# A fused Mamba-2 and MLP kernel: C.B^T kept in SBUF, f32 products in 64-column halves, new order of stages

**Profiler page.** How to read it: one execution, slowest core, us unless ns; L and a number is a source line. 1 busy time by engine, 2 the same in 40 slices (tenths; PEclk the granted TensorE clock), 3 DMA queues, 4 the chain that set the end, 5 groups by cost and what they waited for, 6 DMA issues and landing times.

```text
span 205.8 us, 3926 instructions; the slowest of 8 cores (202.1 to 205.8 us)
## 1 busy us (share of the span) xinstructions
PE 196.2 (95%) x1384; PEld 174.0 (85%) x1384; DVE 152.2 (74%) x291; ACT 164.2 (80%) x325; POOL 152.3 (74%) x146
## 2 busy tenths in 40 slices
PE   7899998999999999999998999997899999999993
PEld 6699897998999878787888898897898878798882
DVE  2657879982899998699995167955589999915503
ACT  2588564699997999999898999469489999989700
POOL 2119368769998869795898599968990979795481
PEclk9999999999999999999999999999999999999999
DMA  3899899539799999779989967087292058300001
GB/s 101 261 336 239 149 296 326 216 96 265 212 313 215 234 230 252 230 125 282 193 215 163 294 217 258 0 149 287 57 296 111 30 162 218 132 0 3 0 2 51
DMA packets 13172, 37.12 MB, mean 180 GB/s; under 512 B 1312, under 2 KB 2528, under 8 KB 12384
## 3 DMA queue, kind: packets, MB, share of 16 engines
q1 hardware_dynamic: 13152, 36.86, 65.5%
HBM read 36.53 MB, written 0.33 MB: 179 GB/s over the span
## 4 chain that ended last, share of the span: by engine, by line
PE 57%; DMA 18%; POOL 13%; DVE 4%; issue 3%; SPq 2%; ACT 1%; DVEq 0%; POOLq 0%
PE pf L666 13%; PE po L615 11%; PE ph L147 10%; PE pxy L602 10%; DMA wraw<-w_xz 6%; DMA srow<-cs_rows 6%; POOL wlo L435 5%; PE pz L147 4%; PE pxy L147 4%; DMA w1raw<-w 3%; DMA lrow<-ln_rows 3%; PE pt L585 3%; POOL w1lo L441 2%; POOL oraw L469 1%; POOL res L491 1%
## 5 line engine op out<-in xcount | busy, mean ns | idle before, releaser
L435 POOL TENSOR_TENSOR wlo<-wraw,whi 128x512 fp32r<-128x512 f32 x32 | 42.8, 1353 | 19.2 <-DVE whi L923 19.2
L666 PE MATMUL pf<-w2raw,h 128*128 128x256 f32 x192 | 44.0, 379 | 0.0
L932 DVE SCALAR_TENSOR_TENSOR xt<-pxy,par,xt 128x255 f32<-128x255 f32 (+2 forms) x96 | 38.6, 471 | 6.9 <-ACT xt L774 6.9
L666 PEld LDWEIGHTS pf<-w2raw,h 128*128 128x128 f32 x192 | 35.5, 190 | 4.3
L950 DVE TENSOR_TENSOR dec<-dec,pz 128x768 f32<-128x768 f32 x32 | 29.4, 946 | 7.6 <-ACT dec L807 7.5
L805 ACT ACTIVATE dec<-srow,tokpar 128x256 f32<-128x256 f32 x64 | 31.9, 498 | 0.9 <-POOL dec L456 0.8
L615 PE MATMUL po<-oraw,yg 128*128 128x256 f32 x128 | 30.2, 381 | 0.0
L923 DVE CAST whi<-wraw 128x1024 fp32r<-128x1024 f32 x16 | 15.8, 988 | 14.7 <-DMA wraw<-w_xz 14.0
L615 PEld LDWEIGHTS po<-oraw,yg 128*128 128x128 f32 x128 | 23.3, 189 | 3.3 <-issue 0.5
L441 POOL TENSOR_TENSOR w1lo<-w1raw,w1hi 128x1024 fp32r<-128x1024 f32 x10 | 24.6, 2462 | 1.9 <-DVE w1hi L929 1.9
L147 PE MATMUL ph<-fhi,w1hi 128*128 128x256 f32 x80 | 23.7, 296 | 1.7 <-POOL w1lo L441 1.4
(11 more groups left out here) (122 smaller groups left out, 477.2 us busy)
## 6 DMA issues: line engine op xcount, KB each, us to landing
wraw<-w_xz SPq DMA_DIRECT2D x16, 512.0 KB, 9.0
srow<-cs_rows SPq DMA_DIRECT2D x16, 512.0 KB, 7.8
w2raw<-w SPq DMA_DIRECT2D x6, 1024.0 KB, 11.1
w1raw<-w SPq DMA_DIRECT2D x10, 512.0 KB, 7.4
oraw<-w_out SPq DMA_DIRECT2D x16, 257.0 KB, 6.7
lrow<-ln_rows SPq DMA_DIRECT2D x5, 384.0 KB, 8.0
w1raw<-w SPq DMA_DIRECT2D x3, 256.0 KB, 5.7
dec<-w_bcdt SPq DMA_DIRECT2D x1, 384.0 KB, 7.2
```

The costliest lines, as they stand in the source:

```text
L435: pool.tensor_tensor(wlo[:, q % 2, part], wraw[:, q % 3, part], whi[:, q % 2, part].bitcast(F32), ALU.subtract).then_inc(w_split, 1)
L666: last = pe.matmul(pf[:, t * DM:(t + 1) * DM], h[:, j, t * P:(t + 1) * P], w2raw[:, l % 2, j, :], start=(j == t == 0), stop=(j == KH - 1), ...
L932: return dve.scalar_tensor_tensor(dst[:, k:TOK], src[:, 0:TOK - k], par[:, p0 + TAPS - 1 - k:p0 + TAPS - k], dst[:, k:TOK], ALU.mult, ALU.add)
```

**Timings so far.**

| what | value |
|---|---|
| time, median of 2 runs | 208.98 us (207.0 and 210.95) |
| profiled execution: time; span of its slowest core | 207.56 us; 205.8 us |
| spans of the 8 cores; granted TensorE clock | 202.1 to 205.8 us; 0.998 to 1.0 |
| busy: TensorE matmul, its weight load | 196.2 us (95%), 174.0 us (85%) |
| busy: VectorE, ScalarE, GpSimd | 152.2, 164.2, 152.3 us |
| chain that ended last: PE, DMA, GpSimd, VectorE | 57%, 18%, 13%, 4% |
| VectorE, decays times C.B^T (L950) | 32 operations, mean 946 ns |

**Computes.**

```python
xn = layernorm(x)                                   # x: (8, 256, 256)
# branch 1: Mamba-2, 64 heads of 64, state 128, chunks of 128 tokens
z, xbc, dt = split(xn @ W_in)                       # 256 -> 4096 + (4096 + 256) + 64
xbc = silu(causal_conv1d(xbc, conv_w) + conv_b);  dt = softplus(dt + dt_bias)
y = einsum('ign,jgn,ijh,jhp->ihp', C, B, L, dt * x) # L = exp of masked differences of cumsum(dt * A)
y = y + (what earlier chunks carry over) + D * x
yg = y * silu(z)
attn = (yg * rsqrt(mean(yg * yg) + eps) * norm_w) @ W_out   # 4096 -> 256
# branch 2: six MLP blocks 256 -> 1024 -> 256, with layernorm after the first five
for i in range(6):
    u = gelu(u @ W1[i].T + B1[i]) @ W2[i].T + B2[i] + u
    if i < 5: u = layernorm(u) * G[i] + Bn[i]
return x + attn + u
```

**Change tried.** C.B^T is computed once, into `po` before `output_rows` uses it, and ScalarE copies it to SBUF, where VectorE reads it for all pairs. The f32 products of `output_rows` and `second` go through `product`, which splits them into two halves of 64 output rows whenever the last shape that TensorE ran was that of `outputs`, and leaves them whole otherwise. VectorE adds the two halves of the squares before TensorE sums them. The last two tiles of `second` run by token half, the second half into the bank `pt`. Nearly all places in the order are new (a few lines are shown).

```diff
 PAIR_AT = {
-    "outputs": [40, 44, 45, 51, 52, 57, 58, 65, 101, 102, 108, 109, 115, 116, 125, 126],
-    "output_rows": [46, 53, 55, 56, 59, 63, 82, 87, 107, 111, 112, 114, 118, 124, 129, 131],
-    "tokens": [11, 17, 25, 33, 39, 49, 54, 62, 80, 88, 100, 103, 106, 113, 119, 121],
+    "outputs": [43, 45, 47, 50, 53, 60, 61, 66, 100, 102, 105, 109, 110, 121, 124, 126],
+    "output_rows": [46, 51, 54, 58, 59, 64, 82, 88, 106, 107, 108, 114, 122, 125, 128, 129],
+    "tokens": [11, 15, 27, 36, 39, 42, 55, 57, 78, 85, 89, 91, 94, 111, 115, 118],
...
 MLP_AT = {
-    "second0": [3, 23, 43, 72, 98, 120],
-    "second1": [4, 24, 47, 74, 99, 128],
-    "second2": [5, 26, 48, 76, 104, 130],
-    "second3": [6, 27, 50, 77, 105, 132],
+    "second0": [3, 23, 44, 71, 99, 119],
+    "second1": [5, 25, 48, 73, 101, 123],
+    "second2": [6, 26, 49, 77, 103, 131],
+    "second3": [7, 28, 52, 79, 104, 132],
...
+            width = [P]
+            def product(dst, lhs, rhs, start, stop):
+                for lo in range(0, P, width[0]):
+                    cs = slice(lo, lo + width[0])
+                    last = pe.matmul(dst[cs], lhs[:, cs], rhs, start=start, stop=stop, skip_group_check=True)
+                return last
...
             def outputs(q):
+                width[0] = HD          # every other stage but the two products sets it to P
...
             def project_z(q):
-                if q >= GROUP and q % GROUP == 0:
-                    pe.wait_ge(l_done, E * q)
...
             def output_rows(q):
-                        last = pe.matmul(po[:, t * DM:(t + 1) * DM], yg[:, q % 3, e, t * P:(t + 1) * P],
-                                         oraw[:, q % OB, e, 0:DM], start=(q == e == t == 0), ...
+                        last = product(po[:, t * DM:(t + 1) * DM], yg[:, q % 3, e, t * P:(t + 1) * P],
+                                       oraw[:, q % OB, e, 0:DM], q == e == t == 0, ...
...
             def second(l, i):
+                if l == NL - 1 and i == len(duo) - 1:
+                    pe.wait_ge(gelu_done, KH * NL)
+                    pe.wait_ge(xtok_done, NQ)
+                    for t in range(T):
+                        dst = pf[:, 0:DM] if t == 0 else pt[:, 0:DM]
+                        for j in duo[i]:
+                            last = product(dst, h[:, j, t * P:(t + 1) * P], w2raw[:, l % 2, j, :],
+                                           t == 1 and j == duo[i][0], j == KH - 1)
+                        last.then_inc(second_done, 1)
+                    return
...
-            def product_g(q):
-                pe.wait_ge(z_done, q + GROUP)
-                pe.matmul(pz[:, 0:TOK], bct[:, 0, 0:P], bct[:, 1, :], start=True, stop=True)
-                pe.matmul(pz[:, TOK:LW], bct[:, 0, P:], bct[:, 1, P:], start=True,
+            def product_g():
+                pe.wait_ge(bct_done, 1)
+                pe.wait_ge(tokraw_done, 1)
+                pe.wait_ge(relu_done, 1)
+                pe.matmul(po[:, 0:TOK], bct[:, 0, 0:P], bct[:, 1, :], start=True, stop=True)
+                pe.matmul(po[:, TOK:LW], bct[:, 0, P:], bct[:, 1, P:], start=True,
                           stop=True).then_inc(g_ready, 1)
...
             def mean_squares():
+                pe.wait_ge(folded, 1)
                 for t in range(T):
-                    for e in range(E):
-                        last = pe.matmul(pz[:, t:t + 1], sqacc[:, e, t * P:(t + 1) * P], ones[:, 0:1],
-                                         start=(e == 0), stop=(e == E - 1))
+                    last = pe.matmul(pz[:, t:t + 1], sqacc[:, 0, t * P:(t + 1) * P], ones[:, 0:1],
+                                     start=True, stop=True)
...
+            def copy_g():
+                act.wait_ge(g_ready, 1)
+                act.copy(gmat[:], po[:, 0:LW]).then_inc(g_done, 1)
...
             def times_g(q, e):
-                dve.tensor_tensor(d, d, pz[:, 0:LW].unsqueeze(1).broadcast_to([P, HPT, LW]),
+                dve.tensor_tensor(d, d, gmat[:].unsqueeze(1).broadcast_to([P, HPT, LW]),
                                   ALU.mult).then_inc(l_done, 1)
...
+            def fold_squares():
+                dve.wait_ge(sq_added, NQ)
+                dve.tensor_tensor(sqacc[:, 0], sqacc[:, 0], sqacc[:, 1], ALU.add).then_inc(folded, 1)
...
-            dve.wait_ge(second_done, KH * NL)
-            for t in range(T):
-                dve.wait_ge(part_done, t + 1)
-                dve.tensor_tensor(hid[:, t, :], pf[:, t * DM:(t + 1) * DM], u[:, t, :],
-                                  ALU.add).then_inc(rows_done, 1)
+            dve.wait_ge(part_done, T)
+            dve.wait_ge(second_done, KH * NL - 1)
+            dve.tensor_tensor(hid[:, 0, :], pf[:, 0:DM], u[:, 0, :], ALU.add).then_inc(rows_done, 1)
+            dve.tensor_tensor(u[:, 1, :], pf[:, DM:], u[:, 1, :], ALU.add).then_inc(part_done, 1)
+            dve.wait_ge(part_done, T + 1)
+            dve.wait_ge(second_done, KH * NL)
+            dve.tensor_tensor(hid[:, 1, :], pt[:, 0:DM], u[:, 1, :], ALU.add).then_inc(rows_done, 1)
```

More of the change, by code:

```diff
@@ L58 @@
[L58 to L75, removed]
@@ L76 @@
-    "load_w": [None, None, None, 2, 5, 7, 10, 9, 15, 24, 34, 41, 44, 45, 46, 51],
-    "load_o": [17, 21, 19, 25, 13, 28, 42, 37, 33, 36, 48, 49, 55, 60, 62, 64],
+    "outputs": [43, 45, 47, 50, 53, 60, 61, 66, 100, 102, 105, 109, 110, 121, 124, 126],
+    "output_rows": [46, 51, 54, 58, 59, 64, 82, 88, 106, 107, 108, 114, 122, 125, 128, 129],
+    "tokens": [11, 15, 27, 36, 39, 42, 55, 57, 78, 85, 89, 91, 94, 111, 115, 118],
+    "project_x": [1, 4, 10, 14, 20, 24, 30, 34, 65, 69, 75, 76, 81, 86, 92, 97],
@@ new lines @@
+    "project_z": [2, 8, 12, 16, 19, 29, 32, 35, 56, 63, 72, 80, 84, 87, 95, 113],
+    "conv0": [1, 2, 11, 13, 20, 24, 36, 42, 74, 76, 82, 88, 89, 98, 105, 108],
+    "silu_z": [3, 6, 10, 15, 18, 28, 32, 37, 63, 72, 78, 86, 92, 100, 113, 136],
+    "silu_x": [4, 8, 19, 29, 31, 33, 55, 56, 79, 90, 91, 94, 101, 112, 114, 124],
+    "decays0": [23, 26, 45, 47, 49, 52, 57, 61, 67, 77, 84, 110, 117, 119, 129, 133],
+    "decays1": [25, 27, 46, 48, 50, 53, 60, 66, 68, 83, 107, 111, 118, 122, 132, 134],
@@ new lines @@
+    "square": [51, 58, 62, 64, 70, 71, 87, 95, 115, 116, 120, 127, 130, 135, 137, 138],
+    "scale_o": [18, 20, 33, 39, 40, 42, 54, 59, 74, 76, 81, 86, 90, 92, 97, 99],
+    "copy_tokens": [7, 14, 35, 38, 41, 54, 59, 65, 85, 96, 97, 99, 103, 121, 125, 131],
+    "finish": [32, 38, 41, 43, 46, 53, 54, 59, 85, 89, 90, 95, 101, 103, 107, 108],
+    "w_hi": [None, None, 1, 5, 9, 13, 15, 20, 29, 33, 58, 60, 65, 68, 71, 78],
+    "taps": [2, 3, 11, 14, 16, 17, 28, 31, 62, 63, 64, 70, 76, 77, 82, 84],
@@ new lines @@
+    "mask_rows": [15, 17, 27, 30, 32, 35, 38, 41, 47, 52, 62, 77, 80, 82, 93, 94],
+    "times_g0": [22, 27, 34, 36, 39, 42, 47, 50, 66, 79, 81, 87, 92, 99, 102, 105],
+    "times_g1": [26, 30, 35, 37, 40, 45, 49, 56, 74, 80, 83, 88, 93, 100, 104, 106],
+    "add_squares": [36, 44, 45, 46, 50, 60, 70, 78, 85, 87, 91, 96, 98, 100, 101, 102],
+    "w_lo0": [None, None, 2, 5, 8, 13, 16, 22, 28, 34, 51, 56, 63, 66, 69, 75],
+    "w_lo1": [None, None, 3, 6, 9, 14, 19, 23, 31, 37, 53, 57, 64, 67, 73, 79],
@@ L78 @@
+    "load_srow": [None, None, 15, 21, 22, 24, 25, 29, 32, 34, 40, 54, 50, 58, 64, 63],
+    "load_w": [None, None, None, 2, 3, 6, 7, 13, 17, 20, 23, 36, 41, 44, 45, 51],
+    "load_o": [8, 14, 19, 26, 28, 27, 35, 39, 48, 56, 49, 47, 53, 59, 61, 60],
 }
 ONCE_AT = {
[L82 to L87, removed]
+    "silu_bc": 5,
+    "steps_by_token": 9,
+    "copy_steps": 9,
+    "store_rows": 9,
+    "step_rows": 11,
@@ L88 @@
+    "first_rows": 11,
+    "mean_squares": 130,
+    "fold_squares": 109,
+    "product_g": 31,
+    "copy_g": 30,
 }
 MLP_AT = {
[L92 to L105, removed]
-    "second0": [3, 23, 43, 72, 98, 120],
-    "second1": [4, 24, 47, 74, 99, 128],
-    "second2": [5, 26, 48, 76, 104, 130],
-    "second3": [6, 27, 50, 77, 105, 132],
-    "x_hi": [10, 33, 66, 90, 122, None],
-    "hidden0": [None, 13, 40, 70, 96, 127],
@@ L112 @@
[L112 to L120, removed]
+    "load_first0": [None, 1, 10, 33, 38, 52],
+    "load_first1": [None, 5, 12, 30, 43, 57],
+    "load_second": [None, 4, 18, 37, 42, 55],
@@ new lines @@
+    "load_rows": [None, 16, 31, 46, 62, None],
+    "inverse_deviation": [4, 21, 43, 65, 83, None],
+    "bias_rows": [1, 26, 55, 68, 89, None],
+    "residual": [12, 29, 61, 71, 95, None],
+    "w1_lo0": [None, 7, 24, 48, 58, 84],
+    "w1_lo1": [None, 10, 25, 49, 72, 88],
+    "transposes": [13, 33, 62, 83, 112, None],
+    "first0": [None, 17, 37, 67, 90, 116],
+    "first1": [None, 18, 38, 68, 93, 117],
+    "first2": [None, 21, 40, 70, 96, 120],
+    "first3": [None, 22, 41, 74, 98, 127],
@@ new lines @@
+    "second0": [3, 23, 44, 71, 99, 119],
+    "second1": [5, 25, 48, 73, 101, 123],
+    "second2": [6, 26, 49, 77, 103, 131],
+    "second3": [7, 28, 52, 79, 104, 132],
+    "x_hi": [12, 34, 69, 93, 123, None],
```

(64 more changed lines are left out.)

3 lines of the change are left out of this document (removed).

**Estimate beforehand.** TensorE, busy for 95% of the span, was taken to bound the kernel. Shape changes 1.0, halves -1.3, removed work 1.5 and order 1.5 gave 2.7 us off about 207.3: 204.5 us predicted, range 201.0 to 208.5.

**After the run.** New time over old: 1.103, so slower.

| | before | after |
|---|---|---|
| time, median | 209.61 us (10 runs, 206.94 to 223.91) | 228.45 us (11 runs, 228.13 to 230.5) |
| ratio after / before, 95% interval | | 1.103 (1.0983 to 1.1077) |
| profiled execution: time, span | 207.56, 205.8 us | 228.06, 226.3 us |
| TensorE, VectorE, GpSimd busy | 196.2, 152.2, 152.3 us | 214.9, 173.2, 172.6 us |
| granted TensorE clock, mean by core | 0.998 to 1.0 | 0.867 to 0.886 |

The change made the kernel 10% slower.

The account below looks back on a forecast made before the run.

Parts of the forecast that it names:

- VectorE's products stay at 0.95 us: VectorE's 32 products with C.B^T, now reading both operands from SBUF, were taken at 0.95 us each.
- the strongest way to the other side: VectorE's two-SBUF-operand products slow GpSimd's SBUF subtractions, waits double twice over, 212 us; slower by over 2%: chance 0.09.
- The new order gives back about 1.5 us of TensorE's waits: TensorE's waits for low parts of z weights (2.6 us) and MLP weights (1.4): about 1.5 us expected back.
- Changes of shape cost 0.19 us each: TensorE entering or leaving the 64-column shape of `outputs`: about 0.19 us per change, five changes fewer give 1.0 us.
- halves give back more than they save: Split f32 products on TensorE: twice the records give back 1.3 us, against 1.0 us saved in shape changes.
- the eleven and six that were counted: Runs of `outputs` between other shapes on TensorE: about eleven in the old order, about six in the new.
- the extra of 0.09 us per stage: Products in halves on TensorE: some 0.09 us extra for 16 records, about fifteen stages, 1.3 us given back.
- 1.5 us from the second C.B^T product, the folded squares and the last addition: Work off TensorE's stream and the end path: 0.65 us, 0.4 us and 0.42 us, together 1.5 us.

**Why the prediction was wrong.**

The prediction was 204.5 us, within 201.0 to 208.5; the kernel took 228.45 us, 10% more than before (ratio 1.103, 1.0983 to 1.1077).

**The main cause: VectorE's product with C.B^T now has both operands in SBUF, and it and GpSimd's operations block each other.** The 32 products went from 946 to 1464 ns on average, GpSimd's busy time from 152.3 to 172.6 us, and TensorE had to wait for the products. With this part of the change alone, in the old order, the kernel took 221 us (ratio 1.065, 1.0606 to 1.0696); with the operand taken away again from the complete set of operations in the old order, a scaling by a constant in its place, it took 209.65 (ratio 1.0061).

**The second cause: the granted clock of TensorE falls to 0.81 on nearly all cores.** It had fallen on 44 of 48 core pairs with the change. Before, it had on 5 of 184, though in the ten executions beside the change, whose clock by core is not on record, four took 220.0 to 223.9 us, where others with a fallen pair took 219.1 to 232.6. A core whose clock held took 218.7 us with the change, one whose clock fell 225.8, and the time is that of the slowest core: 7 us. Both the new order and the operand bring the fall. With the operand taken away the clock fell on 15 of 24 pairs in the new order and on none of 40 in the old; with all operations and the operand in the old order on 9 of 20; with C.B^T in SBUF alone on 4 of 24, one pair in four of six executions, which therefore took 225.7 to 226.0 us and not 221.

The two costs overlap, so they do not add for every path: in the new order, on cores whose clock had fallen, taking the operand away gained only 4.2 us (225.8 to 221.6), and with full clock 8.6 (218.7 to 210.1), since a slower TensorE waits less for others (with C.B^T in SBUF alone, 2.1 us for the products on a core at fallen clock and 7.0 on one at full clock). Cores at full clock lose 14 us by the whole change (204.6 to 218.7), cores at fallen clock 4.4 (221.4 to 225.8). By the order in which parts are put in, it is 13 us for the operand at full clock (207.7 to 221) and about 7 for order and clock together (221 to 228.45); part of those 7 are the operand's too, by the falls that it brings.

Point by point:

- *VectorE's products stay at 0.95 us, and the case in which two SBUF operands slow GpSimd is only the strongest way to the other side, at 212 us.* This step failed. The mechanism was seen, but left out of the sum and made too small: it was priced through GpSimd's wait rows alone. The cost falls on VectorE as well, whose products are just ahead of `outputs`, so TensorE waited 7.0 us for them on a core at full clock with this part of the change alone, a wait that stood at zero before and that no doubling of old waits can give. The kernel took 221 us with this part alone, 9 above the 212 of the warning.
- *The granted clock stays as it was.* This was assumed without being said, since the clock of before was 1.0 throughout. It failed, and cost 7 us on the cores that set the time.
- *The new order gives back about 1.5 us of TensorE's waits.* It failed. The waits for weights went as forecast (2.6 us for the z weights before, no longer in the list after). But with the operand taken away from both, cores at full clock took 205.9 us in the old order and 210.1 in the new: 4 us worse, not 1.5 better. With the operand in place it was 1.8 us (216.9 and 218.7); the 4 us are in part the scaling, which was itself held up more in the new order (1164 ns on average, 909 in the old). The rest is in part new waits, 5.1 us in all for the low part of the MLP's input from VectorE (2132 ns each in the new order, 1242 in the old; this subtraction too reads two SBUF tensors) and 1.4 us for ScalarE's copy of the transposed tokens.
- *Changes of shape cost 0.19 us each, and halves give back more than they save.* The first part held: 0.22 us into the products and 0.16 out at the fallen clock. TensorE's stretches of work with products 64 wide went from nine to five, for the eleven and six that were counted. The second did not hold: four f32 products took 2.10 us in halves and whole alike, so the extra of 0.09 us per stage, 1.3 us in all, does not exist for them. The 2.76 us from which it was taken held a change of shape: in the kernel before, 16 records of `outputs` took 1.45 us and 32 took 2.76, so that 16 more cost 1.31, nearly the 1.30 of whole products. Back in whole products the kernel took 230.15 us, so the halves were worth about 1.7 us in the new order (the two times are from different groups; by core, at fallen clock, 228.0 against 225.8); alone in the old order they changed nothing that could be measured (ratio 0.9985, 0.995 to 1.0021).
- *1.5 us from the second C.B^T product, the folded squares and the last addition.* The pieces came in as sized at the end (sums of squares 0.79 to 0.40 us, one last addition of 0.42 us for two). Against the operand they vanish: all operations together in the old order took the same 217 us per core as C.B^T in SBUF alone.

What brings the clock down is open. It is not the halves (whole products: 13 of 16 pairs). The new order brings it without the second operand (15 of 24 pairs, 0 of 40 in the old places), and with the operand the fall was more frequent in either order (44 of 48 and 9 of 20 pairs, though in different groups of runs). In five traces in which it was looked at the fall came some 4 to 6 us after TensorE had come back from a pause or had started. With C.B^T in SBUF alone this pause was the wait for the products: on one core TensorE was busy for 0.37 of the microsecond from 77 us and the clock fell in the one from 83, on another the same waits left it at 1.0. So a pause may be part of it, and was not shown to be. A single pause of 3.4 us in the kernel before brought no fall on 16 pairs; shorter ones in a row, as stood ahead of the falls, were not tried. The Trainium skill, on "TensorE: Matmul & The Clock Gate", section "Seeing it yourself", tells of a peak-current limiter that takes a whole die to 13/16 of the clock, 81.2%, once three of its cores run dense matmuls, and holds it while the load lasts. The level agrees with the 0.81 here. The extent does not: the clock fell by pairs of cores, with the other pair of the same die at 1.0. Nor does the end: on core 4 of the kernel after, 0.81 began at 44 us and 1.0 was back at 204 us, with TensorE still busy for 7.6 of the 8 us from 208. The measurement decides.

**What to carry to other kernels.**

Before an operand is moved from PSUM to SBUF, ask which engine reads it with what else: a VectorE `tensor_tensor` with both inputs in SBUF must take turns with GpSimd, and where both are busy for three quarters of the span, as here, price it as a wait on both sides, at up to the length of the other's operation each time. An edit that takes an operand away for an experiment can contend as well; look at the least and the greatest duration of the stand-in before its time is used. An order found for one set of durations is worth little with other durations; time the moved operand in the old order first, which would have shown 6.5% here. With all eight cores at work compare the granted clock by core before times are explained, and split the spans by it.

**What the runs showed of the hardware.**

- The granted clock falls to 0.81 in pairs of cores and stays there for long: from 12 to 172 us on core 6, from 44 to 204 us on core 4 of the same execution, 160 us in both. How often it falls depends on the order of the work (15 of 24 pairs against 0 of 40) and on VectorE's operand (9 of 20 against 0 of 40), and it costs 17 us where TensorE bounds (204.6 to 221.4 us in the kernel before) but 7 where it waits for others (218.7 to 225.8).
- Four f32 products of 128x128x256 take the same time as eight products of half the width, 2.10 us at 0.81.
- A pause of 3.4 us in dense work cost 5 us, through a granted clock of 0.50 in the microseconds behind it.
- VectorE scaled 128x768 f32 in place in SBUF by a constant in 0.53 us at the least, where the product of two tensors of that size took 0.92; beside a busy GpSimd either went up to some 2 to 3 us (2743 and 3147 ns).
